# POOL adds the first half of an exps' row in the block of that row, and the norm operations follow an addition

## The edit

POOL's order within the blocks is written anew. The addition of pair 0 of row k moves from the block behind its exps into the block of the exps, to the block's end; pair 1 stays in the block behind and comes first there. With this the residual stands behind both pairs of k = 3, and split 5 behind both pairs of k = 2. The norm operations of blocks 1 and 5 stand behind the addition of pair 0 of k = 1. The bias moves from block 1 to block 0; its load is issued in the same place as before.

```diff
-LAG_BIAS = 17
+LAG_BIAS = 16
...
-                            if b := at(s, i, LAG_BIAS - 3):
+                            if b := at(s, i, LAG_BIAS - 2):
                                 load_r(b)
...
             def blocks(s):
                 for i in range(BLOCKS):
-                    e, ei = at(s, i, LAG_EXP + 1), (i - LAG_EXP - 1) % BLOCKS
-                    adds = e and ei % 4 > 0
                     t = (i - LAG_LO) % BLOCKS
-                    splits = t < HT and (h := at(s, i, LAG_LO))
-                    if adds:
-                        add_tiles(e, ei // 4, ei % 4, 0)
+                    if (i - 1) % 4 > 0 and (b := at(s, i, LAG_EXP + 1)):
+                        add_tiles(b, (i - LAG_EXP - 1) % BLOCKS // 4, (i - 1) % 4, 1)
+                    if i == 0 and (b := at(s, i, LAG_BIAS)):
+                        add_bias(b)
                     if i == 4 and (b := at(s, i, LAG_RESID)):
                         add_residual(b)
-                    if splits and t == HT - 1:
-                        split_hidden(h, t)
-                    if adds:
-                        add_tiles(e, ei // 4, ei % 4, 1)
-                    if splits and t < HT - 1:
-                        split_hidden(h, t)
-                    if i == 1 and (b := at(s, i, LAG_BIAS)):
-                        add_bias(b)
+                    if t < HT and (b := at(s, i, LAG_LO)):
+                        split_hidden(b, t)
+                    if i % 4 > 0 and (b := at(s, i, LAG_EXP)):
+                        add_tiles(b, i // 4, i % 4, 0)
                     if i == 5 and (b := at(s, i, LAG_STAT)):
                         inverse_deviation(b, 0)
                     if i == 1 and (b := at(s, i, LAG_STAT2)):
                         inverse_deviation(b, 1)
```

## What the kernel has to compute

```python
q, k, v = lowrank(x, Uq, Vq, bq), lowrank(x, Uk, Vk, bk), lowrank(x, Uv, Vv, bv)   # 8 heads of 32
attn = softmax(q @ k.T / sqrt(32)) @ v
x = layernorm(x + attn)
gate, up = x @ wg.T, x @ wu.T                  # 256 -> 768, int weights / 127
x = layernorm(x + (silu(gate) * up) @ wd.T)    # 768 -> 256
```

## The kernel as it stood

| what | value |
|---|---|
| time, median of 3 | 1777.04 us |
| profiled execution: its time, and its span | 1775.5 us, 1773.7 us |
| PE busy | 1675.9 us (94%) |
| POOL busy | 1397.3 us (79%) |
| DVE busy | 1256.5 us (71%) |
| ACT busy | 1117.8 us (63%) |
| mean granted clock of PE | 0.987 |

### Profiler output for the unedited kernel

The page is one execution under the profiler, slowest core; times in us unless marked ns, Lnnn a source line. Parts: engine busy times, 40 slices in busy tenths (PEclk is TensorE's granted clock), DMA queues, the critical chain, the costliest instruction groups (busy, mean ns, idle before and its releaser), DMA issues.

```text
span 1773.7 us, 31624 instructions
## 1 busy us (share of the span) xinstructions
PE 1675.9 (94%) x9512; PEld 1090.9 (62%) x9512; DVE 1256.5 (71%) x2422; ACT 1117.8 (63%) x2122; POOL 1397.3 (79%) x903
## 2 busy tenths in 40 slices
PE   5778999999999999999999999999999999999986
PEld 4434666666666666666666666666666666666654
DVE  4665777777777777777777777777777777777643
ACT  0345676666666666666676666667666666766643
POOL 0256988888898888889888888988888889888883
PEclk9889999999999999999999999999999999999999
DMA  4554455455545544554554455455445545544200
GB/s 109 96 102 96 87 121 94 98 105 110 110 95 116 106 93 97 110 113 96 112 114 88 95 113 112 93 113 120 83 98 118 108 98 104 121 89 96 64 25 24
DMA packets 117116, 174.81 MB, mean 99 GB/s; under 512 B 18240, under 2 KB 54720, under 8 KB 116928
## 3 DMA queue, kind: packets, MB, share of 16 engines
q1 hardware_dynamic: 116928, 172.62, 47.3%
HBM read 53.02 MB, written 16.78 MB: 39 GB/s over the span
## 4 chain that ended last, share of the span: by engine, by line
PE 56%; issue 16%; POOL 12%; ACT 7%; DVE 6%; DMA 1%; SPq 1%; POOLq 0%; DVEq 0%; ACTq 0%
PE ps_f L696 10%; PE ps_st L621 9%; PE ps_f L710 9%; PE ps_s L600 8%; PE ps_pv L636 8%; POOL tile_sum L417 4%; POOL x L429 4%; PE ps_m L647 4%; ACT probs L816 3%; POOL hid_lo L447 3%; PE ps_m L678 2%; DVE row_neg L997 2%; ACT x L835 1%; PE ps_m L667 1%; DVE hid L1054 1%
## 5 line engine op out<-in xcount | busy, mean ns | idle before, releaser
L997 DVE TENSOR_REDUCE row_neg<-ps_s 128x1 f32<-128x512 f32 x1024 | 693.4, 683 | 302.5 <-PE ps_s L600 295.4
L816 ACT ACTIVATE probs<-ps_st 128x512 f32<-128x512 f32 x1024 | 601.1, 599 | 300.5 <-PE ps_st L621 253.6
L417 POOL TENSOR_TENSOR tile_sum<-tile_sum,probs 128x1024 f32<-128x1024 f32 x256 | 608.4, 2394 | 4.6 <-ACT probs L816 4.6
L621 PE MATMUL ps_st<-g_stack,k_stack 100*128 100x512 f32 x1024 | 451.2, 441 | 2.6 <-issue 2.3
L600 PE MATMUL ps_s<-k_stack,g_stack 98*128 98x512 f32 x1024 | 415.7, 407 | 29.0 <-DMA g_stack<-c_rows 12.1
L696 PE MATMUL ps_f<-x_t,gu_hi 128*128 128x512 f32 x1536 | 423.0, 398 | 5.9 <-DVE tanh_g L1044 3.8
L413 POOL TENSOR_TENSOR tile_sum<-probs 128x1024 f32<-128x1024 f32 x128 | 303.9, 2396 | 102.1 <-ACT probs L816 72.3
L696 PEld LDWEIGHTS ps_f<-x_t,gu_hi 128*128 128x128 f32 x1536 | 287.3, 189 | 81.3 <-DVE tanh_g L1044 6.7
L621 PEld LDWEIGHTS ps_st<-g_stack,k_stack 100*128 100x128 f32 x1024 | 194.9, 190 | 193.4 <-issue 137.3
L636 PE MATMUL ps_pv<-probs,x_v 128*32 128x512 f32 x2048 | 277.1, 613 | 0.0
L447 POOL TENSOR_TENSOR hid_lo<-hid,hid_hi 128x512 fp32r<-128x512 f32 x192 | 246.0, 1288 | 23.0 <-ACT hid_hi L857 23.0
(11 more groups left out here) (113 smaller groups left out, 1622.3 us busy)
## 6 DMA issues: line engine op xcount, KB each, us to landing
k_stack<-xt SPq DMA_DIRECT2D x256, 128.0 KB, 2.5
g_stack<-gt_hi SPq DMA_DIRECT2D x128, 256.0 KB
x_a<-in_L_attn_x SPq DMA_DIRECT2D x32, 512.0 KB, 7.7
k_stack<-xt SPq DMA_DIRECT2D x256, 64.0 KB, 2.1
g_stack<-gt_lo SPq DMA_DIRECT2D x64, 256.0 KB
x_v<-in_L_attn_x SPq DMA_DIRECT2D x64, 256.0 KB, 6.1
x_r<-in_L_attn_x SPq DMA_DIRECT2D x32, 512.0 KB, 6.9
out_x<-x SPq DMA_DIRECT2D x32, 512.0 KB, 2.6
```

The costliest lines, as they stand in the source:

```text
L417: nc.gpsimd.tensor_tensor(total, total, probs[:, here % RING, heads, :], ALU.add).then_inc(add_done, 1)
L621: mm(ps_st[:, j % 2, :], k_stack[0:ROWS, slot, k * P:(k + 1) * P], g_stack[0:ROWS, slot, :], start=True, stop=True).then_inc(st_ready, 1)
L816: nc.scalar.activation(probs[:, here % RING, j, :], ps_st[:, j % 2, :], ACT.Exp).then_inc(exp_done, 1)
L997: v.tensor_reduce(row_neg[:, g, j, q:q + 1], ps_s[:, q % 2, :], AX.X, ALU.max, negate=True).then_inc(max_done, 1)
```

## A guess before measuring

PE was taken as dense, so its waits for POOL in blocks 4 and 7 count: 1.75 and about 1.7 us, 3.4 a batch, times 28 is 95 us, or 1872; a little absorbed gives 1868 us, range 1810 to 1895.

## Timing with the edit

Change in run time: +6.1%.

The changed kernel takes 1884.51 us (median of 4 runs, 1882.46 to 1886.04) where the kernel before takes 1777.09 us: 107.4 us more, a ratio of 1.0606 with a 95% interval of 1.0587 to 1.0624. The prediction was 1868 us.

The account below looks back on a forecast made before the run.

Parts of the forecast that it names:

- The residual: Block 4: DVE waits for the residual, predicted to end at 816.06 us, 1.75 later; PE's sums of block 5 slip as much.
- Its other count: Block 4, residual: gains 0.8 us by starting ahead of the norm's moments, loses 2.4 by the addition now ahead of it.
- Split 5: Block 7, down projection: POOL takes 13.7 us from block 5's sums to split 5's end, was 11.7; PE waits about 1.7 more.
- The norms: Blocks 1 and 5: norms come some 4 us behind PE's sums, about when ACT wants them; nothing added.
- The count of batches: Whole kernel: some 28 of 32 batches have all the work beside them, each 3.4 us longer, 95 us together.
- the last step: Whole kernel: a little may be absorbed, so the forecast went from 1872 us to 1868 us.
- The strongest way to the other side: Blocks 4 and 7: DVE and PE have slack, POOL's 0.7 us earlier start shows in 28 batches, 1757 us; chance of faster 0.07.

## Afterwards

### Why the prediction was right, and where it was short

The main cause of the 107.4 us: POOL works in order, and the new order put one more addition of 2.39 us ahead of two operations that other engines wait for. This made 28 batches longer by 1.6 and by 1.8 us, 96 us together. With the residual and split 5 put back in their places, and the rest of the change kept, the kernel took 1775.8 us, a ratio of 1.0001 to the kernel before (0.9991 to 1.0011).

- The residual. The prediction counted POOL's work from the end of PE's sums of block 1: six additions, the norm operations, two splits and the residual, 20.84 us, 1.75 more than before. Measured: 20.81 us, 1.7 more. (Its other count, 0.8 us gained and 2.4 lost, makes only 1.6; POOL began 0.18 us behind the sums, so the gain was 0.6.) DVE's wait went from 0.8 to 2.5 us, and the stretch between PE's sums of block 1 and block 5 from 24.7 to 26.3 us, 1.6 more. With the residual alone put back it was 24.75 us again.
- Split 5. The prediction counted 13.7 us behind PE's sums of block 5 where PE comes for it after 11.94, so a wait of 1.7 us. Measured: 13.65 us and a wait of 1.8. With split 5 alone put back PE's wait was gone, and the kernel took 1820.1 us, 64.4 less than the changed one.
- The norms. The prediction added nothing for them, as they come about when ACT wants them. In the changed kernel ACT waits 16.4 us for them in the whole run, 12.2 before; with everything but the norms and the early addition undone the time was that of the kernel before. With the norms alone put back ahead of the addition the kernel took 1908.9 us, so their new place saves some 24 us of the loss, 20 of them by the earlier start that the prediction counted as a gain (0.7 us a batch).
- The count of batches and the last step. The prediction took 28 batches of 3.4 us, 95 us. That fits: over 28 batches the stretches from block 1 to block 5 grew by 1.61 us on average, and those from block 5 to block 1, without the four in which the clock fell, by 1.81; 28 x 3.42 is 96 us. Then it took 4 us off as "absorbed", without a row for it. This is the step that failed: nothing was absorbed. It also left out the kernel's end, where the last three stretches between sums take 75.1 us instead of 69.7 (69.7 again with split 5 put back), and the clock below. 96 + 5.4 + 6.4 is 107.8 us; between the first and the last of PE's sums the two profiles differ by 107.7 us.
- The clock, which the prediction did not have. PE's wait for split 5 is in some batches followed by matmuls at a granted clock of 0.50, its lower level of 1.2 GHz, and such a stretch lasts 1.6 us longer. There are 4 of these in the changed kernel's profile, 6.4 us, and no such stretch in that of the kernel before. With the residual alone put back there were 14, and the kernel took 1853.7 us, 30.8 less than the changed one, where the undone wait alone gives 45 (1.6 us in 28 batches) and ten more falls take 16 back.

The range, 1810 to 1895 us, held the time. The strongest way to the other side, that DVE and PE have slack and POOL's earlier start shows through, can be judged too: with residual and split 5 in their old places the residual ended 0.6 us earlier behind the sums than before, DVE's wait for it fell from 0.8 us to 0.2 at most, and the time did not move. The chain of waits of the kernel before ran through POOL and this residual; taking time out of it there gave nothing, as a path through PE's own matmuls is as long. With both put back the chain runs through them from the sums of block 1 and reaches DVE's next hidden values, to which both paths lead, at 816.34 us; the path over the residual reached them at 816.33.

### What to carry to other kernels

An engine with idle time (POOL was busy 79%) is still not free to reorder: count, from the event that starts its work, what stands ahead of each result that another engine waits for, and compare that with when the other engine comes for it. A result that is ready just as it is wanted marks a place where one more operation ahead costs nearly its full excess (here 1.6 of 1.7 us, and all of 1.8), and an earlier one gains nothing. A chain of waits says which path is long, not that it is the only one of its length; a variant that shortens it by itself is the test.

### What the runs showed that was not expected

A wait of 1.8 us on PE, the same in every batch, is in some of them followed by a fall of the granted clock from 1.00 to 0.50 for a few us, in others not: with the residual alone put back 14 stretches lasted 30.1 to 30.2 us instead of 28.6. The matmuls ahead of the wait and the first two behind it ran at the full clock; a few matmuls later one took 0.41 us instead of 0.28. With split 5 put back the wait was gone, and so were these falls, while DVE's wait for the residual was still there, which made PE's stretch 1.6 us longer in waits of at most 0.9 us. The Trainium skill, "TensorE: Matmul & The Clock Gate", section "HAM oscillation — how this bites in real kernels", describes waits of some 3 to 5 us for a DMA ahead of each tile, after each of which TensorE goes on at its lower clock. This trace agrees that such a wait costs a second time, here 1.6 us behind 1.8; but here the wait was shorter, and the clock fell in only 14 of 28 batches. What decides in which batches it falls, and why it fell more often with the residual put back, was not tried.
